# A screening bound from the cosine parts of the odd spectrum, and x1's transposes one step later

### What is the reference?

```python
def _L0_cond_ref(x, weights, condition):                 # x: 32 x 64 x 1024
    return jnp.einsum('bct,bcd->bdt', x, weights[condition])

def _L0_attn_ref(x):
    f = jnp.fft.rfft(x[:, None], axis=-1)
    corr = jnp.fft.irfft(f * jnp.conj(f), n=L, axis=-1)  # autocorrelation, L = 1024
    weights, delay = jax.lax.top_k(corr, 6)
    tmp_corr = jax.nn.softmax(weights, axis=-1)
    ...                                                  # x rolled by each delay
    return jnp.sum(pattern * tmp_corr[..., None], axis=-2)[:, 0]

def _L0_cond2_ref(h, W, b, coeff, mask):                 # mask: 32 x 1024 x 1024, int32
    output = jnp.einsum('bsi,oi->bso', h, W) + b
    sign = 2 * mask - 1
    return output + jnp.einsum('bsi,bio->bso', h, sign) * coeff[:, None, None]

def reference(...):
    x = x + _L0_attn_ref(_L0_cond_ref(x, L0_cond_weights, itok))
    return x + _L0_ffn_ref(_L0_cond2_ref(x, L0_cond2_W, L0_cond2_b, coeff, mask),
                           L0_ffn_w_int, L0_ffn_w_scale, L0_ffn_bias)   # int8 matmul
```

### What does the change do?

The screen uses only the cosine parts: one fold in place of two, two transposes in place of four, four spectrum matmuls in place of eight, two correlation matmuls in place of four, and evacuations of half the width. The factor on lag 0 is 0.8 in place of 0.75. x1's transposes move from step 10 to step 11, and with them ScalarE's and VectorE's parts, the bias addition, the conditioning matmuls and their evacuation, each by one step; VectorE's maximum of the pair before moves from step 13 to step 11. Some scratch tiles lie elsewhere.

```diff
--- before.py
+++ after.py
@@ -34,8 +34,9 @@
 
 
 
+
 GAP = 104.0
-KEEP = 0.75
+KEEP = 0.8
 
 
 DVE_STEPS = (1, 3, 4, 12, 13, 15)
@@ -45,8 +46,7 @@
     t = np.arange(QT) + 0.5
     k = 2 * np.arange(QT) + 1
     w = 2 * np.pi / L
-    fwd = np.stack([np.cos(w * np.outer(t, k)), np.sin(w * np.outer(t, k))])
-    fwd = fwd.reshape(2, 2, P, QT).transpose(2, 0, 1, 3).reshape(P, 4 * QT)
+    fwd = np.cos(w * np.outer(t, k)).reshape(2, P, QT).transpose(1, 0, 2).reshape(P, 2 * QT)
     inv = np.zeros((P, 2, TAU))
     inv[:, :, :QT + 1] = (2 / L * np.cos(w * np.outer(k, np.arange(QT + 1)))).reshape(2, P, QT + 1).transpose(1, 0, 2)
     return (np.ascontiguousarray(fwd, dtype=np.float32), inv.reshape(P, 2 * TAU).astype(np.float32),
@@ -115,12 +115,12 @@
         tok = sb("tok", [1, B], I32)
 
 
-        fwd, inv = sb("fwd", [P, 4, QT], BF16), sb("inv", [P, 2, TAU], BF16)
+        fwd, inv = sb("fwd", [P, 2, QT], BF16), sb("inv", [P, 2, TAU], BF16)
         eye16, ones = sb("eye16", [P, P], BF16), sb("ones", [P, 1], BF16)
         odd = sb("odd", [P, HALF], F32)
-        fold = sb("fold", [P, 2, QT], BF16)
-        folded_t = sb("folded_t", [P, 4, P], BF16)
-        power_t = sb("power_t", [P, 4, P], BF16)
+        fold = sb("fold", [P, QT], BF16)
+        folded_t = sb("folded_t", [P, 2, P], BF16)
+        power_t = sb("power_t", [P, 2, P], BF16)
         other, gap = sb("other", [P, 1], F32), sb("gap", [P, 1], F32)
         clear = sb("clear", [P, 1], BF16)
         flag = sb("flag", [1, 1], I32)
@@ -133,8 +133,8 @@
         prob = sb("prob", [P, 8], F32)
         lag = sb("lag", [P, 8], U32)
         part_sum = sb("part_sum", [P, 2], F32)
-        bit_u = over("power_t", "bit_u", [P, 10, 8], U32)
-        bit, bit_not = (over("power_t", name, [P, 10, 8], F32, at) for name, at in (("bit", 320), ("bit_not", 640)))
+        bit_u = over("odd", "bit_u", [P, 10, 8], U32)
+        bit, bit_not = (over("odd", name, [P, 10, 8], F32, at) for name, at in (("bit", 320), ("bit_not", 640)))
         spare = [over(f"xs{q}", f"spare{q}", [P, 2, L], F32) for q in range(2)]
 
         amax_cols = sb("amax_cols", [P, PAIRS + 1], F32)
@@ -145,7 +145,7 @@
         both = over("odd", "both", [P, 1], BF16, 32 * 8)
 
 
-        fwd_in = over("h2t", "fwd_in", [P, 4 * QT], F32)
+        fwd_in = over("h2t", "fwd_in", [P, 2 * QT], F32)
         inv_in = over("h2t", "inv_in", [P, 2 * TAU], F32, 4 * L)
         warm = over("h2", "warm", [P, HALF], BF16)
         w_words = over("x0", "w_words", [P, KC, L // 4], I32)
@@ -306,23 +306,22 @@
             def fold_transposed(n):
                 pe.wait_ge(fold_sb, n + 1)
                 pe.wait_ge(y_sb, n + 1)
-                for c in range(4):
-                    mm = pe.matmul(quarters(0)[:, c, :], fold[:, c // 2, (c % 2) * P:(c % 2 + 1) * P], eye16[:],
-                                   start=True, stop=True)
+                for c in range(2):
+                    mm = pe.matmul(quarters(0)[:, c, :], fold[:, c * P:(c + 1) * P], eye16[:], start=True, stop=True)
                 mm.then_inc(dt_mm, 1)
 
             def spectrum(n):
                 pe.wait_ge(dt_sb, n + 1)
-                for j in range(4):
+                for j in range(2):
                     for c in range(2):
-                        mm = pe.matmul(quarters(1)[:, j, :], fwd[:, 2 * (j // 2) + c, (j % 2) * P:(j % 2 + 1) * P],
-                                       folded_t[:, 2 * (j // 2) + c, :], start=(c == 0), stop=(c == 1))
+                        mm = pe.matmul(quarters(1)[:, j, :], fwd[:, c, j * P:(j + 1) * P], folded_t[:, c, :],
+                                       start=(c == 0), stop=(c == 1))
                 mm.then_inc(f_mm, 1)
 
             def odd_correlation(n):
                 pe.wait_ge(sq_sb, n + 1)
-                for j in range(4):
-                    mm = pe.matmul(ab[:, 0, 0:TAU], power_t[:, j, :], inv[:, j % 2, :], start=(j == 0), stop=(j == 3))
+                for j in range(2):
+                    mm = pe.matmul(ab[:, 0, 0:TAU], power_t[:, j, :], inv[:, j, :], start=(j == 0), stop=(j == 1))
                 mm.then_inc(corr_mm, 1)
 
             def count_clear(n):
@@ -440,9 +439,9 @@
                     if s == 8 and o >= 0:
                         pe.wait_ge(ht_sb, 2 * o + 1)
                         transpose_h2(o, 1, 1)
-                    if s == 10 and n < PAIRS:
+                    if s == 11 and n < PAIRS:
                         transpose_x1(n)
-                    if s == 13 and m < PAIRS:
+                    if s == 14 and m < PAIRS:
                         cond_y(m)
 
             table = inv[:].rearrange("p a t -> p (a t)")[:, 0:HALF]
@@ -490,12 +489,12 @@
             def evac_folded(n):
                 act.wait_ge(dt_mm, n + 1)
                 wait(act, f_mm, n)
-                nc.scalar.activation(folded_t[:], quarters(0), ACT.Copy).then_inc(dt_sb, 1)
+                nc.scalar.activation(folded_t[:], quarters(0)[:, 0:2, :], ACT.Copy).then_inc(dt_sb, 1)
 
             def squares(n):
                 act.wait_ge(f_mm, n + 1)
                 wait(act, corr_mm, n)
-                nc.scalar.activation(power_t[:], quarters(1), ACT.Square).then_inc(sq_sb, 1)
+                nc.scalar.activation(power_t[:], quarters(1)[:, 0:2, :], ACT.Square).then_inc(sq_sb, 1)
 
             def exponentials(n):
                 act.wait_ge(top_sb, n + 1)
@@ -585,11 +584,11 @@
                         squares(n)
                     if s == 10 and n < PAIRS:
                         exponentials(n)
-                    if s == 11 and n < PAIRS:
+                    if s == 12 and n < PAIRS:
                         xt_high(n)
                     if s == 12 and p + 3 < PAIRS:
                         load_x(p + 3)
-                    if s == 14 and m < PAIRS:
+                    if s == 15 and m < PAIRS:
                         evac_y(m)
                     if s == 15 and n < X1_KEPT:
                         store_x1(n)
@@ -650,8 +649,7 @@
                 nc.vector.tensor_tensor(odd[:], first, last, ALU.subtract).then_inc(odd_sb, 1)
                 dve.wait_ge(odd_sb, m + 1)
                 first, last = odd[:, 0:QT], odd[:, HALF - 1:QT - 1:-1]
-                nc.vector.tensor_tensor(fold[:, 0, :], first, last, ALU.subtract)
-                nc.vector.tensor_tensor(fold[:, 1, :], first, last, ALU.add).then_inc(fold_sb, 1)
+                nc.vector.tensor_tensor(fold[:], first, last, ALU.subtract).then_inc(fold_sb, 1)
 
             def screen(n):
                 dve.wait_ge(corr_mm, n + 1)
@@ -845,12 +843,12 @@
                         evac_h2(o, 1, 1)
                     if s == 10:
                         both_parts(2 * p)
-                    if s == 11 and n < PAIRS:
+                    if s == 11 and o >= 0:
+                        abs_max(o)
+                    if s == 12 and n < PAIRS:
                         xt_low(n)
-                    if s == 12 and n < PAIRS:
+                    if s == 13 and n < PAIRS:
                         add_bias(n)
-                    if s == 13 and o >= 0:
-                        abs_max(o)
                     if s == 15 and m < PAIRS:
                         folds(m)
                     if p == LAST and s in (5, 6, 11, 12, 14):
```

### What did one profiled run look like?

The page is one execution under the profiler, slowest core; times in us unless marked ns, Lnnn a source line. Parts: engine busy times, 40 slices in busy tenths (PEclk is TensorE's granted clock), DMA queues, the critical chain, the costliest instruction groups (busy, mean ns, idle before and its releaser), DMA issues.

```text
span 486.8 us, 6313 instructions
## 1 busy us (share of the span) xinstructions
PE 462.2 (95%) x2208; PEld 325.9 (67%) x2216; DVE 317.0 (65%) x465; ACT 316.7 (65%) x384; POOL 3.2 (1%) x12
## 2 busy tenths in 40 slices
PE   6976999999999999999999999999999999999996
PEld 2454777777777777777777777777777878444442
DVE  0495657575757575757575757575757475678886
ACT  1487585858585858585858585858585748256562
POOL 2000000000000000000000000000000000000000
PEclk9997999999999999999999999999999999999999
DMA  8999999999999999999999999999999995784344
GB/s 321 374 408 407 389 402 382 386 375 406 399 398 372 406 389 396 374 406 399 387 386 401 386 400 390 391 381 404 386 395 330 343 375 207 291 357 174 134 167 175
DMA packets 50557, 173.36 MB, mean 356 GB/s; under 512 B 8274, under 2 KB 8402, under 8 KB 50386
## 3 DMA queue, kind: packets, MB, share of 16 engines
q1 hardware_dynamic: 45762, 156.28, 83.0%
q10 hardware_dynamic: 4752, 16.58, 8.9%
HBM read 157.11 MB, written 15.73 MB: 355 GB/s over the span
## 4 chain that ended last, share of the span: by engine, by line
PE 82%; DVE 8%; DMA 3%; issue 3%; DVEq 1%; ACT 1%; SPq 1%
PE dif L363 21%; PE lin L380 11%; PE lin L381 11%; PE lin L382 11%; PE ab L303 6%; PE dif L476 5%; DVE y L751 4%; PE ab L339 4%; PE lin L476 3%; PE ab L476 3%; DMA ring_i<-in_mask 2%; PE dif L294 2%; DVE h2t L793 2%; PE ab L346 2%; PE ab L318 1%
## 5 line engine op out<-in xcount | busy, mean ns | idle before, releaser
L526 ACT ACTIVATE ring<-ring_i 128x1024 fp32r<-128x1024 int32 x160 | 164.9, 1053 | 11.0 <-DMA ring_i<-in_mask 10.1
L363 PE MATMUL dif<-ring,xs 128*128 128x512 f32 x512 | 171.3, 418 | 0.6 <-issue 0.6
L363 PEld LDWEIGHTS dif<-ring,xs 128*128 128x128 f32 x512 | 91.0, 190 | 21.8 <-issue 6.7
L380 PE MATMUL lin<-w_hi,xw 128*128 128x512 f32 x256 | 102.4, 400 | 0.8 <-DVE h L788 0.8
L381 PE MATMUL lin<-w_lo,xw 128*128 128x512 f32 x256 | 100.7, 393 | 0.0
L382 PE MATMUL lin<-w_hi,xs 128*128 128x512 f32 x256 | 100.5, 392 | 0.0
L774 DVE TENSOR_SCALAR ring<-ring_i 128x1024 fp32r<-128x1024 int32 x96 | 64.8, 687 | 6.2 <-DMA ring_i<-in_mask 5.7
L380 PEld LDWEIGHTS lin<-w_hi,xw 128*128 128x128 f32 x256 | 48.3, 189 | 16.9 <-DVE h L788 6.7
L382 PEld LDWEIGHTS lin<-w_hi,xs 128*128 128x128 f32 x256 | 48.4, 189 | 10.9
L381 PEld LDWEIGHTS lin<-w_lo,xw 128*128 128x128 f32 x256 | 48.3, 189 | 10.3
L781 DVE SCALAR_TENSOR_TENSOR h<-dif,coef,h 64x1024 f32<-64x1024 f32 x31 | 39.7, 1279 | 11.7 <-ACT h L533 11.5
(11 more groups left out here) (100 smaller groups left out, 451.8 us busy)
## 6 DMA issues: line engine op xcount, KB each, us to landing
ring_i<-in_mask SPq DMA_DIRECT2D x256, 512.0 KB, 6.8
x<-in_x ACTq DMA_DIRECT2D x16, 512.0 KB, 6.6
x_scratch<-y ACTq DMA_DIRECT2D x14, 512.0 KB, 6.7
back<-x_scratch SPq DMA_DIRECT2D x14, 512.0 KB, 10.7
out<-back SPq DMA_DIRECT2D x14, 512.0 KB, 2.6
w_raw<-in_w2t SPq DMA_DIRECT2D x8, 512.0 KB, 13.1
w_words<-in_wqt SPq DMA_DIRECT2D x1, 1024.0 KB, 7.6
fwd_in<-in_t_fwd ACTq DMA_DIRECT2D x1, 512.0 KB, 7.0
```

Source lines behind the costliest of these rows:

```text
L363: mm = pe.matmul(dif[par][:, i, :], lhs, ring[:, t % R, i * HALF:(i + 1) * HALF], start=(c == 0), stop=(c == KC - 1))
L380: pe.matmul(lin[:, i, :], xw[:, k, :], w_hi[:, k, cols], start=(k == 0), stop=False)
L526: nc.scalar.activation(ring[:, t % R, :], ring_i[:, t % R, :], ACT.Copy, scale=2.0, bias=-1.0)\
```

### How long did it take before?

| | |
|---|---|
| median of 3 runs | 489.79 us (488.28 to 490.19) |
| profiled execution, own time | 488.55 us |
| its span | 486.8 us |
| TensorE busy, granted clock | 462.2 us (95%), 0.987 |
| VectorE, ScalarE busy | 317.0 us, 316.7 us (65% each) |
| HBM read, written | 157.11 MB, 15.73 MB |
| issue to landing of a 512 KB transfer | masks 6.8 us, final output 2.6 us (medians) |
| idle VectorE ahead of the screen's maximum (line 658) | 38.2 us |

### Faster or slower?

Run time went down by 1.1%.

| | before | after |
|---|---|---|
| median, same chip | 487.89 us (6 runs, 486.82 to 490.19) | 483.0 us (6 runs, 482.07 to 483.25) |
| profiled execution, its span | 488.55 us, 486.8 us | 483.25 us, 481.5 us |
| ratio after/before | | 0.9888, 95% interval 0.9861 to 0.9914 |

A forecast was written before the change was run, and what follows sets the result against it. TensorE paced the body, but the mask DMA was expected to limit the gain: about 7 us from the body at 400 GB/s plus 3 us once, about 10 us saved, giving 480 us, range 473 to 487.

The forecast's parts named there:

- TensorE paced the body before: In the body TensorE sets the pace at 24.26 us a pair, with the mask DMA close behind.
- TensorE alone would save 1.04 us a pair and end near 474 us: Body: removed matmuls plus the vanished wait save 1.04 us a pair, about 15.6 us over 15 pairs.
- The removed matmuls: Half of three matmul groups on the chain of waits goes: (0.24 + 0.46 + 0.44) / 2 = 0.57 us a pair.
- The wait at x1's transposes: TensorE's stop of about 0.47 us a pair for VectorE's evacuation should go, as later transposes gain about 1.14 us.
- The DMA cannot follow: Mask DMA in the body: 410 GB/s needed, about 400 likely, so 23.8 us a pair and about 7 us saved.
- Chunks held ahead give about 3 us once: Chunks now waiting converted ahead of TensorE give about 3 us once, as that lead shrinks.
- The sum: Likeliest saving about 10 us: about 7 us from the body at 400 GB/s, about 3 us once from the lead.
- VectorE's new order before the conditioning matmuls: Maximum (1.21 us) and a conversion (0.69 us) precede VectorE's part of x1's transposes; about 0.8 us of slack counted.
- The slow loop over lags: If the weaker bound fails for one pair, 513 turns of exact correlation give about 1,900 us; slower overall: chance 0.04.

### Why was the prediction mostly right, and where its sizes were off?

**The outcome.** The kernel went from 487.89 to 483.0 us; forecast were 480 us within 473 to 487, and faster with a chance of 0.83. The saving, 4.9 us, is half of the 10 us forecast; the time came as near as 3 us because the kernel before ran at 487.89 us, not at the 489.79 us that the forecast started from. The main cause: TensorE became 1.03 us a pair faster, but after two such pairs the mask DMA, already near its limit, set the pace at 23.99 us a pair in place of 24.23, so only 0.24 us of the 1.03 reached the clock in ten of the pairs. It was shown by leaving a fifth of the mask traffic out: then the change is worth 13.8 us (488.39 to 474.55 us) in place of 5. That the stop was VectorE's order and not the DMA is ruled out for most of it: with the addition that TensorE needs moved ahead of the conversion that waits for a chunk, pairs still took 23.83 us.

**That TensorE paced the body before: right.** Leaving that traffic out of the old kernel changed nothing (ratio 0.9999).

**TensorE alone would save 1.04 us a pair and end near 474 us: right in sum, 1.03 us a pair and 474.55 us, but by luck: two errors cancel.** The end time agrees by luck too: 15.6 us over 15 pairs were forecast, and 13.8 us came, since only 13 pairs ran at this pace, but from a kernel before that took 488.4 and not 489.79 us. The removed matmuls were put at 0.57 us; with the cosine screen alone pairs fell by 0.36 us, because the 0.23 us taken from the spectrum matmuls only made TensorE wait as much longer (0.21 us) for VectorE's addition of the linear part right behind them. A place on the chain is no proof that a piece can be cut there: the next releaser stood close behind. The wait at x1's transposes was put at 0.47 us; with the later step alone pairs fell by 0.68 us. The row of the trace counted the stop from the end of the matmul before, as the profile models it; counted from the pace at which matmuls start, 0.23 us apart, it was 0.66 us.

**The DMA cannot follow: right, the term that decided the time.** The guess was 400 GB/s and 23.8 us a pair; it came to 397 GB/s and 23.99 us. That small miss halves the gain, since a pair moves about 9.5 MB and 1% of rate is 0.24 us. Part of it was not the DMA's: with the addition of the linear part ahead of the conversion, the DMA did move 400 to 401 GB/s, and the pairs it paced took 23.83 to 23.86 us. In the kernel as changed the ten pairs that the DMA paced gave 242.35 - 239.92 = 2.4 us.

**Chunks held ahead give about 3 us once: too large.** Two pairs ran at TensorE's pace before the waits of ScalarE and VectorE for the DMA lengthened a pair. At 23.20 in place of 23.99 us they gained 2 x 0.79 = 1.6 us over the DMA's pace. Not all of the lead could be used up, as the forecast assumed: VectorE works in program order, so a conversion that waits for its chunk holds up the addition that TensorE needs. With that addition moved ahead of the conversion three to four pairs ran at 23.2 us, and the kernel took 481.3 to 481.7 us.

**The sum.** From the first to the last addition of the linear part, counted against the kernel before, the body is shorter by 2.06 us in the first two pairs, 2.43 in the next ten and 1.26 in the last two, which move less by DMA: 5.75 us, less 0.46 us by which the first pair ended later, are the 5.3 us of the spans. Forecast were about 10: 7 by the pace of the pairs and 3 by the chunks held ahead.

**VectorE's new order before the conditioning matmuls: no cost seen.** In the kernel after TensorE shows no wait for VectorE's part of x1's transposes, also not with a fifth of the mask loads left out, when the DMA hides nothing. Only with the addition of the linear part one step earlier did it wait, 3.3 us in all. With the later step alone the kernel was as fast as with the whole change (0.9874 beside 0.9887). The slow loop over lags that a failed screen would start did not run.

**What else could explain it.** If DMA latency and not its rate held the pairs, a ring of nine slots would have cost time: it took 482.81 us at 7.6 us to landing, where ten slots have 9.0. If the count of transfers mattered, loads of 1 MB would have helped: they took 484.32 us at 399 GB/s. A ring of eight slots, with the earlier addition, took 486.03 us with much scatter; in its profiled execution (484.33 us) most of the loss came in and behind the last pair, where TensorE stopped 1.99 us for a chunk and then ran some 3 us at a granted clock of 0.50. Why the other executions were longer stays open.

### What carries over to other kernels?

Before counting what an engine saves, divide the bytes of a loop by the shorter time and compare with the rate that the DMA has held so far; if it must rise, the saving ends where the DMA does, and two improvements of the same engine will not add up. Measure the pure engine saving by leaving out part of the traffic in both kernels. Where a transfer may come late, put nothing that the pacing engine needs behind its consumer on an in-order engine.

### What did the runs show of the hardware?

The DMA busy share does not grow in step with the rate. From 110 to 340 us (PE, PEld, DVE, ACT, POOL busy, then granted clock, DMA share, GB/s), first the kernel after with a fifth of the mask loads left out, then the kernel before, then the kernel after, both with their whole traffic:

```profile
110.00:340.00 230.00, 228.53 (x1084) 174.61 (x1082) 153.03 (x219) 160.45 (x209) 0.00 (x0) 1.00 0.94 337
```

```profile
110.00:340.00 230.00, 225.31 (x1116) 171.50 (x1114) 149.25 (x219) 161.60 (x203) 0.00 (x0) 1.00 1.01 393
```

```profile
110.00:340.00 230.00, 221.22 (x1051) 169.47 (x1049) 149.85 (x213) 162.84 (x202) 0.00 (x0) 1.00 1.01 397
```

At 337 GB/s the share is already 0.94, yet the same engines moved 397 GB/s at a share of 1.01, so dividing the rate by the share (359 GB/s) understates the room that is left. Share x 16 engines x 230 us over the packets of the stretch gives 152 ns a packet (0.94, 22,712 packets) and 140 ns (1.01, 26,499): the mean time of a packet was shorter at the higher load. But the kernel before already stood at 1.01, and from there the rate rose by at most 2% in any run: this row, in the kernel before, could have warned of the limit. The time to landing was 5.5 us with the fifth left out, 6.7 us in the kernel before and 9.0 us in the kernel after. It tells how far requests run ahead rather than the rate: with the new screen alone it was 6.5 us at 398 GB/s. In the kernel after the rate is not even: slices of 6 us range from 324 to 417 GB/s, and what makes the dips was not found.
